# A graph kernel's eight low-index compares of a group, made by one two-input operation

## What was changed

The eight compares of a group that make `lo_hot`, one for each tile, become one `tensor_tensor` over 8 x 128 columns, made ahead of the group's first `key_hot`. It compares the f16 row of column numbers, repeated for the eight tiles, with the f32 low indices of the tiles, each repeated over 128 columns. `lo_hot` has two buffers of a whole group instead of a ring of 12 tiles, and the operation waits until all counts of the group before last are made. The `key_hot` compares keep their ring.

```diff
-        space = sb("space", [P, 14732])
+        space = sb("space", [P, 14938])
...
-        lo_hot = part(HOT_SLOTS * P // 2).bitcast(F16).rearrange("p (s n) -> p s n", s=HOT_SLOTS)
+        lo_hot = part(2 * TILES * P // 2).bitcast(F16).rearrange("p (s t n) -> p s t n", s=2, t=TILES)
...
                     last = nc.tensor.matmul(
-                        to[:, 0:blocks, TILE_START[t]:TILE_START[t] + width], lo_hot[:, slot, :],
+                        to[:, 0:blocks, TILE_START[t]:TILE_START[t] + width], lo_hot[:, g % 2, t, :],
                         key_hot[:, slot, keys].rearrange("p (h w) -> p h w", h=blocks),
...
                     cols = slice(0, BLOCKS * TILE_WIDTH[t])
-                    v.tensor_scalar(key_hot[:, slot, cols], key_iota[:, cols], word(of_pair, n, 0, t), None, ALU.is_equal)
-                    v.tensor_scalar(lo_hot[:, slot, :], key_iota[:, 0:P], word(of_pair, n, 1, t), None, ALU.is_equal)\
+                    if t == 0:
+                        if n >= 2:
+                            dve.wait_ge(counts_made, (n - 1) * BANKS)
+                        lows = of_pair[:, 1, columns(n % 2, TILES)].rearrange("p (t e) -> p t e", e=1)
+                        every_lo = key_iota[:, 0:P].rearrange("p (t e) -> p t e", t=1)
+                        v.tensor_tensor(lo_hot[:, n % 2, :, :], every_lo.broadcast_to((P, TILES, P)),
+                                        lows.broadcast_to((P, TILES, P)), ALU.is_equal)
+                    v.tensor_scalar(key_hot[:, slot, cols], key_iota[:, cols], word(of_pair, n, 0, t), None, ALU.is_equal)\
                      .then_inc(hot_made, 1)
```

## The program it belongs to

```python
# layer 0
msg = sum(where(rel_type == r, feat[src] @ rel_emb[r], 0) for r in range(8)) * edge_weight
x = layernorm(x + segment_sum(msg, dst))
# layer 1
att = sigmoid(x[src] @ W_att[:d] + x[dst] @ W_att[d:] + b_att)
aggregated = segment_sum((x[src] @ W_msg + b_msg) * att, dst)
# GRU of (aggregated, x), batch norm over the nodes
x = layernorm(x + that)
```

## Where the time went without the edit

| | before |
|---|---|
| time, median of 3 | 2412.5 us |
| time of the profiled execution | 2410.34 us |
| its span | 2408.3 us |
| TensorE (PE) matmul busy | 2012.2 us, 84% |
| VectorE (DVE) busy | 1926.3 us, 80% |
| GpSimd (POOL) busy | 1592.9 us, 66% |
| ScalarE (ACT) busy | 1223.6 us, 51% |
| mean granted clock of TensorE | 0.941 |

### One profiled run, no edit

How to read it: one execution, slowest core, us unless ns; L and a number is a source line. 1 busy time by engine, 2 the same in 40 slices (tenths; PEclk the granted TensorE clock), 3 DMA queues, 4 the chain that set the end, 5 groups by cost and what they waited for, 6 DMA issues and landing times. The chain is left out here.

```text
span 2408.3 us, 43127 instructions
## 1 busy us (share of the span) xinstructions
PE 2012.2 (84%) x13511; PEld 1472.9 (61%) x13511; DVE 1926.3 (80%) x6615; ACT 1223.6 (51%) x2430; POOL 1592.9 (66%) x1621
## 2 busy tenths in 40 slices
PE   2877778778787888988889898989889998989996
PEld 2666666666666666666656666666656655545555
DVE  6877778769697898978778888989888776867766
ACT  2333434335364555555355555555656564657545
POOL 4777777777777777777777777767767777730000
PEclk9888889889899999999899999999999999999998
DMA  5544434345354555555455556556565655554401
GB/s 114 165 130 120 138 112 138 118 117 146 110 147 129 151 145 158 144 145 146 116 159 142 153 136 160 142 141 166 140 159 153 146 140 136 151 127 127 105 1 54
DMA packets 433039, 320.56 MB, mean 133 GB/s; under 512 B 268061, under 2 KB 380017, under 8 KB 432182
## 3 DMA queue, kind: packets, MB, share of 16 engines
q1 hardware_dynamic: 377334, 209.34, 31.1%
q0 software_dynamic: 51584, 105.75, 17.7%
q10 hardware_dynamic: 3892, 2.71, 0.6%
HBM read 214.17 MB, written 103.47 MB: 132 GB/s over the span
## 5 line engine op out<-in xcount | busy, mean ns | idle before, releaser
L730 POOL DMA_INDIRECT space<-in_x,index x1612 | 1591.4, 987 | 545.2 <-issue 477.7
L1020 PE MATMUL psum<-space 128*128 128x182 f16 (+9 forms) x6448 | 840.1, 248 | 156.2 <-DVE space L1374 108.2
L1020 PEld LDWEIGHTS psum<-space 128*128 128x128 f16 x6448 | 587.3, 110 | 471.9 <-issue 192.2
L1039 PE MATMUL psum<-space 128*128 128x112 f32 (+4 forms) x3224 | 675.9, 304 | 141.9 <-DMA space<-in_x,index 141.1
L1095 PE MATMUL psum<-factors,messages 128*128 128x481 f32 (+1 forms) x1568 | 752.3, 580 | 22.3 <-DVE factors L1396 20.7
L1373 DVE TENSOR_SCALAR space<-key_iota,hot_words 128x686 f16<-128x686 f16 (+4 forms) x1548 | 590.6, 382 | 140.0 <-PE psum L1020 139.8
L804 ACT ACTIVATE space<-psum 128x481 f16<-128x481 f32 (+1 forms) x808 | 438.1, 548 | 499.8 <-PE psum L1020 489.1
L1039 PEld LDWEIGHTS psum<-space 128*128 128x128 f32 x3224 | 554.8, 216 | 219.0 <-DMA space<-in_x,index 163.3
L1396 DVE TENSOR_TENSOR factors<-psum,counts_in 128x481 f32<-128x481 f32 (+1 forms) x784 | 485.0, 637 | 102.0 <-ACT psum L838 52.7
L838 ACT ACTIVATE psum<-wide,messages 128x481 f32<-128x481 f32 (+1 forms) x784 | 492.8, 648 | 103.2 <-DVE factors L1396 100.7
L1357 DVE TENSOR_SCALAR space<-iota,select_words 128x112 f32<-128x112 f32 (+4 forms) x1548 | 498.1, 341 | 0.0
(11 more groups left out here) (152 smaller groups left out, 871.3 us busy)
## 6 DMA issues: line engine op xcount, KB each, us to landing
count_table<-space SPq DMA_DIRECT2D x202, 453.2 KB
counts_in<-count_table SPq DMA_DIRECT2D x51, 841.8 KB
counts_in<-count_table SPq DMA_DIRECT2D x90, 360.8 KB
space<-in_x,index POOLq DMA_INDIRECT x1612
counts_in<-count_table SPq DMA_DIRECT2D x14, 481.0 KB
counts_in<-count_table SPq DMA_DIRECT2D x7, 453.2 KB
x_table<-xt_ring SPq DMA_DIRECT2D x49, 64.0 KB, 1.6
space<-x_table SPq DMA_DIRECT2D x1, 3136.0 KB, 11.9
```

Of the source, the lines that this page charges most:

```text
L730: pool.indirect_dma_start(out=gathered[:, s, t, :], out_offset=None, in_=x, in_offset=bass.IndirectOffsetOnAxis(ap=index[:, tile:tile + 1] ...
L1020: last = nc.tensor.matmul(to[:, 0:blocks, TILE_START[t]:TILE_START[t] + width], lo_hot[:, slot, :], key_hot[:, slot, keys].rearrange("p (h ...
L1039: nc.tensor.matmul(to[:, :, TILE_START[t]:TILE_START[t] + width], gathered[:, s, t, :], select[:, n % SELECT_SLOTS, 0:RELS * width].rearra ...
```

## A guess before measuring

The prediction took GpSimd's gathers to bound the sweep. Winning 23 us of gather time and 5 us of waits gave 2412 - 28 = 2384 us; it stated 2386 us, range 2345 to 2440 us.

## Measured

The edit cost 2.8% of the run time.

The changed kernel takes 2480.32 us (median of 4 runs, 2467.55 to 2488.21), the kernel before beside it 2413.59 us. The ratio is 1.0275, 95% interval 1.0216 to 1.0334: it is slower by 2.75%, 67 us. The profiled execution after is the fastest of the four, with a span of 2465.5 us, 57.2 us above the span of before; sums worked out from the traces are to be compared with these 57 us and not with the 67. TensorE's mean granted clock was 0.930 in it, against 0.941 before.

The account below looks back on a forecast made before the run.

Parts of the forecast that it names:

- What paces the kernel: In the sweep, the gathers on GpSimd, not VectorE, set the pace; one each 1.30 us from 600 to 800 us.
- the tail behind them: After the last gather, the remaining time was to be unchanged.
- What the low compares cost: Beside the gathers, one-hot compares cost about 70 us; a third would go with the low compares, winning 23 us.
- The new operation's length: On VectorE, the operation over 1024 columns was put at some 1.25 us, scaled from an add over 448 columns.
- the strongest way to the other side: At the gathers, one per group held 0.6 us, some 170 groups, less 23 us: near 2490 us; slower by over 0.5%: 0.20.
- VectorE loses about 180 us of work: On VectorE, 434 us of compares go and 250 us come back; nearly none of the difference is on the path.
- The waits: GpSimd's waits for TensorE, 38.6 us in all, were to shrink by 5 us as the low compares go.
- The new wait for the counts: On all counts of the group before last, six slots after their issue; it should be met already.

## Review

### Why the prediction was wrong

The main cause of the slowdown: an operation of VectorE that compares two operands in SBUF holds up a gather (GpSimd's indirect load of source rows) that starts inside it until it has ended, and the gathers pace this kernel. In the trace after the change 198 gathers began inside the 1.22 us operation and lasted 112.6 us longer than the usual 0.94 us each; and with that operation replaced by a maximum of the same length and place, which holds none, the kernel took 2370.9 us instead of 2480.3.

- **What paces the kernel: right.** The prediction said that the gathers on GpSimd pace the sweep and that the tail behind them would not change. The last gather started 58.8 us later and the span grew by 57.2 us; in every run the rest behind the last gather's start took 266 to 272 us.
- **What the low compares cost: right in size, in part by luck.** It said that the f16 compares hold the gathers by some 70 us and that a third of it, 23 us, would go with the low ones. The gathers' held time, what they lasted over 944 ns each, was 61.3 us before, and 31.5 us with the low compares gone and the maximum in their place: 30 us. It did not come only from the low compares, which stood for 10.9 us; the `key_hot` compares, which stayed, held less as well (55.6 to 27.1 us). Why is open.
- **The new operation's length: right.** It was put at some 1.25 us and measured 1.216.
- **The step that failed:** the sum counted the new operation only as time on VectorE, off the path, and put its hold on the gathers at nothing. "If it holds up one gather of each group by half its length, 0.6 us" stood there as the strongest way to the other side, at 2490 us, and any slowdown had a chance of 0.20. The runs showed this hold: 112.6 us over 202 operations are 0.56 us each, and the time was 2480. With a gather every 1.25 us and an operation of 1.22 us, nearly every operation had a gather starting inside it (198 of 202). Whether it holds a gather at all the trace of before could not settle: its two-input operations in the sweep read PSUM with one input, and the 293 gathers that began in the product `factors` lost only 1.3 us. The 2490 came so near in part by luck: it has 79 us of longer gathers, where 83.2 were measured, but no change in GpSimd's waits for TensorE, which fell by 30.4 us.
- **A term that was wrong but off the path:** "VectorE loses about 180 us of work". Its busy time fell by 22.3 us, from 1926.3 to 1904.0. The durations of back-to-back operations overlap, so the mean of 269 ns of a compare is not what it occupies. Without any low work VectorE was busy for 1686.6 us; so the 1612 compares occupied 239.7 us, 149 ns each, and the 202 new operations 217.4 us, 1.08 us each.
- **The waits: right in sign, too small.** 5 us of the gathers' waits for TensorE were counted as won. 30.4 us went (38.6 to 8.2), and that is why 83 us of longer gathers made the kernel only some 60 us longer. With the maximum in the operation's place, which holds none, GpSimd waited 29.0 us, so some 21 of the 30 us went together with the hold. That a slower gather has less to wait for fits this, but it was not tried by itself, and with eight two-input compares of 128 columns in the kernel before the gathers were slower too and the waits were 41.2 us. The new wait for the counts cost nothing: with the new buffers and that wait but eight single compares the kernel took 2413.7 us, ratio 1.0010 (0.9995 to 1.0025).

By the medians of the runs, taking all low work away gave 63 us (2414.1 to 2350.9), an operation of that length that holds no gather took 20 us back (2370.9), and the hold took 109 us more (2480.3). So a kernel with an operation of the new length that holds no gather is 43 us faster than the one before, 1.8%; it leaves the compare itself out, so what a compare without the hold would give is not shown exactly. The hold turned that gain into the loss. The profiled execution after is faster than its median; in the traces the last gather starts 99 us later than with the maximum (2097.6 to 2196.7), made up of 113.6 us of longer gathers and 5.5 us of issue, less 20.8 us of waits.

The Trainium skill, "SBUF — State Buffer", section "Who interferes with whom", states that a VectorE instruction with two inputs in SBUF contends with a GpSimd instruction that reads SBUF, through a read interface that both use, and that one with at most one SBUF input outside the two-port modes does not. The traces agree: 112.6 us at the compare of two SBUF operands, 0.2 us at the maximum, 0.8 us at the product with one input in PSUM. The same section says of the two-port performance modes of copies and compares with a scalar that they hold GpSimd too; that agrees with a compare with one SBUF input and a constant, put in the place of the new operation, which took 0.71 us for 1024 columns and held 41.3 us at the gathers that began in it; that it ran in such a mode is taken from its speed alone. Whether a gather's reading of its index column is what is held was not tried.

### What to carry to other kernels

Before merging small VectorE operations into one, look at which engine paces the stretch, and if it is GpSimd with its gathers, at what the new operation reads: where both inputs are in SBUF, count a hold of up to its whole length for each gather that can start inside it, half of it on average (here 0.57 us at an operation of 1.22). Cutting the same compare in two halves brought the kernel from 2480.3 to 2417.0 us, so if such an operation has to be, its length is to be kept short against the gathers' period. Shorter is not always better: with eight two-input compares of 128 columns, each behind a `key_hot` compare in the arrangement of before, the kernel took 2448.9 us, as a gather held by the first compare is held on by the second. And take what small operations occupy from the step between their starts or from the engine's busy time with and without them, not from their mean duration: here 149 ns against 269.

### What the runs showed of the hardware that was not expected

- The gathers held by the two-input operation mostly end 0.82 us after its end, and a free one lasts 0.94 us. An estimate from the two: a gather is stopped some 0.1 us after its start. A gather that started 0.17 us before the operation was not touched.
- A compare with a constant whose input repeats each value over 128 columns ran over 1024 columns in 0.69 us (median), against 1.21 us for the maximum and 1.22 us for the two-input compare. It held gathers that began in it, and also those that began before it: all 41 that began 0.2 to 0.5 us ahead of it ended 0.12 us after its end. An estimate from this: such a compare can stop a gather a second time, some 0.82 us after its start. The two-input compare did not do this to any of the 45 gathers that began as far ahead of it.
- A hold can go on through operations that follow back to back. With the small two-input compare behind each `key_hot` compare, 243 gathers that began in a `key_hot` compare were held until the end of the two-input one. In the kernel with the maximum, the gather at 718.74 us lasted 2.14 us, to 0.81 us after the end of the last of four `key_hot` compares that followed one another.
- What stands in the trace at the `key_hot` compares depends on what is around them: 55.6 us in the kernel before, 52.4 us with eight low compares in a lump, and 15 to 27 us wherever the lows take one operation, two or none. The traces do not say why.
